# Output stored as whole tiles, and an eleven-place activation ring, in the down projection of a quantized transformer layer

## What was changed

`y` becomes [32, 128, 1024], so that one feature tile of 1,024 tokens is contiguous in DRAM. In SBUF the two token halves of a feature tile lie side by side (`row0`: c11 and c12, `row1`: c22 written beside c21), two buffers each, and one accumulating store of 512 KB adds both; a buffer's reuse waits for that one store. The ring has eleven places. Of the next segment's seven operands, a0 is loaded at step 2 of a segment, c3 at step 5, a2 and b1 at steps 13 and 14, and a4, a5, c6 in the last step (before: a0 and c3 at step 1, five in the last step). Places 9 and 10 cover the memory of the group sums, so their loads wait for the end of those. The group sums are loaded after the eighth step's weights instead of the third's, and their matmuls and splits come six steps later.

```diff
--- before.py
+++ after.py
@@ -84,7 +84,7 @@
 KIND_OF = [0] * 32 + [1] * 8 + [2] * 2 + [3]
 KIND_LAST = (31, 39, 41, 42)
 BORD = ("a0", "c3", "a2", "b1", "a4", "a5", "c6")
-NRING = 9
+NRING = 11
 
 
 WSEQ = list(range(24)) + list(range(8, 24))
@@ -117,7 +117,7 @@
     d_id = dram("ident", [128, 128], BF16, "ExternalInput")
     d_grp = dram("grp", [128, 128], BF16, "ExternalInput")
     d_msk = dram("msk", [128, 2], F32, "ExternalInput")
-    d_y = dram("y", [128, NHC, TOK], F32, "ExternalOutput")
+    d_y = dram("y", [NHC, 128, TOK], F32, "ExternalOutput")
     d_hb = dram("hb_scr", [7, 128, NPR, 512], BF16, "Internal")
     d_gs = dram("gs_scr", [4, 128, TOK], F32, "Internal")
 
@@ -197,10 +197,11 @@
         s_bf = at("b_f", 180, 256, F32)
         s_bh = at("b_h", 181, 256, BF16)
         s_bw = [at(f"b_w{i}", 181.5 + 0.5 * i, 256, BF16) for i in range(2)]
-        s_s1 = [at(f"s1_{i}", 182.5 + 2 * i, 512, F32) for i in range(2)]
-        s_s2 = [at("s2_0", 186.5, 512, F32), at("s2_1", 190.5, 512, F32)]
-        s_s4 = [at("s4_0", 188.5, 512, F32), at("s4_1", 192.5, 512, F32)]
-        s_sg11, s_sg12, s_sg21, s_sg22 = (at(f"sg{i}", 190.5 + 2 * i, 512, F32) for i in range(4))
+        s_row = [[at(f"row{r}_{i}", 182.5 + 8 * i + 4 * r, TOK, F32) for i in range(2)] for r in range(2)]
+        s_s1, s_s2 = ([s_row[r][i][:, 0:512] for i in range(2)] for r in range(2))
+        s_o12, s_s4 = ([s_row[r][i][:, 512:TOK] for i in range(2)] for r in range(2))
+        s_sg11, s_sg12, s_sg21, s_sg22 = (at(f"sg{i}", k, 512, F32) for i, k in enumerate(
+            (184.5, 192.5, 194.5, 196.5)))
         s_hao = at("hao", 198.5, 7 * 512, BF16)
         s_h11, s_h12, s_h21, s_h22, s_ht3, s_ht2, s_ht4 = (s_hao[:, i * 512:(i + 1) * 512] for i in range(7))
 
@@ -218,7 +219,6 @@
         s_dbf = at("db_f", 152.5, 512, F32)
         s_dbh = at("db_h", 154.5, 512, BF16)
         s_dbw = [at(f"db_w{i}", 178.5 + i, 512, BF16) for i in range(2)]
-        s_o12 = [at(f"o12_{i}", 194.5 + 2 * i, 512, F32) for i in range(2)]
         s_zh1, s_zh2, s_zhd, s_zl1, s_zl2, s_zld, s_zb1 = (
             at(f"zx{i}", 198.5 + i, 512, BF16) for i in range(7))
         s_zb2, s_zbd = at("zx7", 180.5, 512, BF16), at("zx8", 181.5, 512, BF16)
@@ -246,7 +246,7 @@
         t_xs, a_xs, v_xs = sem("t_xs"), sem("a_xs"), sem("v_xs")
         ld_rg, ld_dst, ld_dsc = sems("ld_rg", NRING), sems("ld_dst", 3), sems("ld_dsc", 2)
         ld_dzw, v_db, a_c = sem("ld_dzw"), sem("v_db"), sem("a_c")
-        st_o = {k: sems(f"st_{k}_", 2) for k in ("c11", "c12", "c21", "c22")}
+        st_row = [sems("st_row0_", 2), sems("st_row1_", 2)]
 
         def wslot(m, u):
             return s_wsl[GU_PLACE[m, u]] if m < NM else s_dsl[DN_PLACE[m, u]]
@@ -294,7 +294,7 @@
                 if m >= 4:
                     e.wait_ge(v_n2, m - 3)
                 e.dma_start(out=s_rr[m % 4][:],
-                            in_=d_y[:, j, t * 512:(t + 1) * 512]).then_inc(ld_rr[m % 4], 16)
+                            in_=d_y[j, :, t * 512:(t + 1) * 512]).then_inc(ld_rr[m % 4], 16)
 
 
             e.wait_ge(t_pv, 16)
@@ -343,7 +343,7 @@
                         e.wait_ge(v_w, 8 * (NM + (x - 3) // 2) + (2 if (x - 3) % 2 == 0 else 4))
                     e.dma_start(out=s_dst[x % 3][:, 0:256 * n],
                                 in_=d_dq[2 * q + i, :, 256 * p0:256 * (p0 + n)]).then_inc(ld_dst[x % 3], 16)
-                if d == 2:
+                if d == 7:
                     load_group_sums()
                 if sg == 3:
                     load_zero_weights(m)
@@ -773,9 +773,9 @@
                 if m % 2 == 0 and 2 <= m <= NM:
                     group_sum((m - 1) // 2)
                     make_t((m - 1) // 2)
-                if m == NM + 4:
+                if m == NM + 10:
                     split_sums_a()
-                if m == NM + 5:
+                if m == NM + 11:
                     split_sums_b()
 
         def prog_scalar(e):
@@ -895,7 +895,7 @@
                 if 2 <= m < NM + 2:
                     e.wait_ge(a_g if m % 2 == 0 else v_h, 4 * (pr - 1) + 1)
                 elif m >= NM + 2:
-                    e.wait_ge(st_o["c11"][m % 2], 16 * ((m - NM) // 2))
+                    e.wait_ge(st_row[0][m % 2], 16 * ((m - NM) // 2))
                 e.activation(out=s_s1[m % 2][:], in_=bk[3 * (m % 2)][:], func=AF.Identity, bias=0.0,
                              scale=1.0).then_inc(a_s, 1)
 
@@ -904,7 +904,7 @@
                 if 1 <= m <= NM:
                     e.wait_ge(a_g if m % 2 == 1 else v_h, 4 * ((m - 1) // 2) + 4)
                 elif m >= NM + 2:
-                    e.wait_ge(st_o["c21"][m % 2], 16 * ((m - NM) // 2))
+                    e.wait_ge(st_row[1][m % 2], 16 * ((m - NM) // 2))
                 e.activation(out=s_s2[m % 2 if m >= NM else 0][:], in_=bk[3 * (m % 2)][:], func=AF.Identity,
                              bias=0.0, scale=1.0).then_inc(a_s, 1)
 
@@ -913,14 +913,14 @@
                 if 1 <= m <= NM:
                     e.wait_ge(a_g if m % 2 == 1 else v_h, 4 * ((m - 1) // 2) + 2)
                 elif m >= NM + 2:
-                    e.wait_ge(st_o["c22"][m % 2], 16 * ((m - NM) // 2))
+                    e.wait_ge(st_row[1][m % 2], 16 * ((m - NM) // 2))
                 e.activation(out=s_s4[m % 2 if m >= NM else 0][:], in_=bk[3 * (m % 2)][:], func=AF.Identity,
                              bias=0.0, scale=1.0).then_inc(a_s, 1)
 
             def copy_c12(m):
                 e.wait_ge(t_p, pos("a5", m))
                 if m >= NM + 2:
-                    e.wait_ge(st_o["c12"][m % 2], 16 * ((m - NM) // 2))
+                    e.wait_ge(st_row[0][m % 2], 16 * ((m - NM) // 2))
                 e.activation(out=s_o12[m % 2][:], in_=bk[3 * (m % 2)][:], func=AF.Identity, bias=0.0,
                              scale=1.0).then_inc(a_c, 1)
 
@@ -963,9 +963,9 @@
                     silu(m // 2, s_sg12, bk[0], 3)
                 if m >= NM:
                     copy_c12(m)
-                if m == NM + 3:
+                if m == NM + 9:
                     high_parts(0)
-                if m == NM + 4:
+                if m == NM + 10:
                     high_parts(1)
 
         def prog_tensor(e):
@@ -1353,7 +1353,7 @@
             for n in range(2 * NHC):
                 t, j = n // NHC, n % NHC
                 e.wait_ge(v_r1, n + 1)
-                e.dma_start(out=d_y[:, j, t * 512:(t + 1) * 512], in_=s_r1c[n % 4][:]).then_inc(st_r1[n % 4], 16)
+                e.dma_start(out=d_y[j, :, t * 512:(t + 1) * 512], in_=s_r1c[n % 4][:]).then_inc(st_r1[n % 4], 16)
 
             def store_ha(pr):
                 e.wait_ge(v_hb, 6 * pr + 6)
@@ -1377,44 +1377,43 @@
                             in_=d_hb[hb_row[k], :, p0:p0 + n, :].rearrange("p a t -> p (a t)")).then_inc(
                                 ld_rg[x % NRING], 16)
 
-            def add_out(m, c, tile, ready, value):
-                jo, t = 2 * down(m)[1] + (c in ("c21", "c22")), c in ("c12", "c22")
-                e.wait_ge(ready, value)
-                e.dma_start(out=d_y[:, jo, t * 512:(t + 1) * 512], in_=tile[:],
-                            accum_op=ALU.add).then_inc(st_o[c][m % 2], 16)
+            def add_row(m, r):
+
+                e.wait_ge(v_c, 3 * m + (1, 3)[r])
+                if r == 0:
+                    e.wait_ge(a_c, m - NM + 1)
+                e.dma_start(out=d_y[2 * down(m)[1] + r], in_=s_row[r][m % 2][:],
+                            accum_op=ALU.add).then_inc(st_row[r][m % 2], 16)
 
             for i in range(4):
                 e.wait_ge(st_r1[i], 16 * 16)
             for pr in range(NPR - 1):
                 store_ha(pr)
-            for k in BORD[:3]:
-                load_ring(0, k)
-            for k in BORD[3:]:
+            for k in BORD:
                 load_ring(0, k)
             store_ha(NPR - 1)
 
             for m in range(NM, NST):
                 sg, q = down(m)
-                ahead = q == NQ - 1 and sg < 3
                 if m > NM:
-                    add_out(m - 1, "c21", s_s2[(m - 1) % 2], v_c, 3 * m)
-                if ahead:
-                    for k in ("a2", "b1", "a4"):
-                        load_ring(sg + 1, k)
-                add_out(m, "c11", s_s1[m % 2], v_c, 3 * m + 1)
-                if ahead:
-                    for k in ("a5", "c6"):
-                        load_ring(sg + 1, k)
-                add_out(m, "c22", s_s4[m % 2], v_c, 3 * m + 2)
-                add_out(m, "c12", s_o12[m % 2], a_c, m - NM + 1)
-                if q == 1 and sg < 3:
-                    e.wait_ge(st_gs, 16 * 4)
-                    load_ring(sg + 1, "a0")
-                    load_ring(sg + 1, "c3")
-            add_out(NST - 1, "c21", s_s2[(NST - 1) % 2], v_c, 3 * NST)
-            for c in ("c11", "c12", "c21", "c22"):
+                    add_row(m - 1, 1)
+                if sg < 3:
+                    if q == NQ - 1:
+                        for k in BORD[4:]:
+                            load_ring(sg + 1, k)
```

(15 more changed lines are left out.)

## What the kernel has to compute

```python
x = x + attn(layernorm(x), Wqkv, bqkv, Wo, bo)          # x: (4, 2048, 4096)
def ffn(x, ...):
    Wg, Wu, Wd = dequant(gate), dequant(up), dequant(down)   # (11008, 4096) twice, (4096, 11008)
    h = silu(x @ Wg.T) * (x @ Wu.T)
    return h @ Wd.T
x = x + ffn(layernorm(x), ...)
# dequant: (q - zeros[group]) * scales[group], group of 128 inputs
```

## The kernel as it stood

| | |
|---|---|
| time, median of 3 runs | 4398.15 us (4396.84 to 4402.31) |
| profiled execution | 4398.77 us, span of its slowest core (core 4) 4397.2 us |
| spans of the 8 cores | 4363.1 to 4397.2 us, granted clock 0.977 to 0.980 |
| TensorE matmul busy | 4213.6 us, 96% |
| VectorE busy | 2821.2 us, 64% |
| ScalarE busy | 588.7 us, 13% |
| down's matmuls with the ring (L1169) | x4816, first at 3216.7 us, last at 4386.6 us |
| DMA share from 3200 us on, software queue / hardware queue | 52.3% / 30.9% of 16 engines |

### Its profile

How to read it: one execution, slowest core, us unless ns; L and a number is a source line. 1 busy time by engine, 2 the same in 40 slices (tenths; PEclk the granted TensorE clock), 3 DMA queues, 4 the chain that set the end, 5 groups by cost and what they waited for, 6 DMA issues and landing times.

```text
span 4397.2 us, 54175 instructions; the slowest of 8 cores (4363.1 to 4397.2 us)
## 1 busy us (share of the span) xinstructions
PE 4213.6 (96%) x19224; PEld 1876.0 (43%) x19224; DVE 2821.2 (64%) x3225; ACT 588.7 (13%) x1008; POOL 345.3 (8%) x465
## 2 busy tenths in 40 slices
PE   6999999986999999999999999999979989999899
PEld 1444444432444444444444444444434434444344
DVE  6142001458778877778777787777856757567575
ACT  0000102341111111111111111111111111111111
POOL 0000000110000000000000000000011212222111
PEclk7999999997999999999999999999999999999999
DMA  7733444484333333323333333333397798999876
GB/s 125 126 66 68 77 77 77 127 267 133 121 107 104 124 112 117 111 103 124 113 114 114 103 122 119 113 115 103 106 259 154 159 221 162 199 189 192 203 175 125
DMA packets 153094, 585.59 MB, mean 133 GB/s; under 512 B 17344, under 2 KB 23520, under 8 KB 119040
## 3 DMA queue, kind: packets, MB, share of 16 engines
q0 software_dynamic: 66192, 232.06, 26.8%
q1 hardware_dynamic: 86640, 350.07, 25.1%
HBM read 523.73 MB, written 125.44 MB: 148 GB/s over the span
## 4 chain that ended last, share of the span: by engine, by line
PE 86%; DMA 8%; DVE 3%; issue 2%; ACT 1%; POOL 0%; SPq 0%; DVEq 0%; ACTq 0%; POOLq 0%
PE bank L1169 67%; PE bank L998 7%; PE bank L1021 5%; DMA ring<-hb_scr 3%; PE bank L1175 2%; DMA rr<-y 2%; PE bank L1059 1%; PE bank L1096 1%; PE bank L1182 1%; DMA xo<-xin 1%; DMA dstg<-dq 1%; DMA x<-xin 1%; PE bank L984 1%; PE bank L1139 1%; PE bank L981 0%
## 5 line engine op out<-in xcount | busy, mean ns | idle before, releaser
L1169 PE MATMUL bank<-t,wsl 128*128 128x512 bf16 x5504 | 1245.8, 379 | 7.0 <-DVE t L628 4.4
L1169 PE MATMUL bank<-ring,dsl 128*128 128x512 bf16 x4816 | 1071.8, 384 | 58.5 <-DMA ring<-hb_scr 39.3
L1169 PE MATMUL bank<-b,wsl 128*128 128x512 bf16 x4128 | 921.7, 380 | 0.0
L1169 PEld LDWEIGHTS bank<-t,wsl 128*128 128x128 bf16 x5504 | 538.8, 98 | 658.3 <-issue 10.6
L1169 PEld LDWEIGHTS bank<-ring,dsl 128*128 128x128 bf16 x4816 | 474.4, 99 | 645.9 <-issue 92.7
L1169 PEld LDWEIGHTS bank<-b,wsl 128*128 128x128 bf16 x4128 | 404.5, 98 | 489.0 <-issue 3.5
L429 DVE SCALAR_TENSOR_TENSOR wsl<-stg,sz 128x2048 bf16<-128x2048 uint16 x258 | 582.2, 2284 | 0.0
L659 DVE TENSOR_TENSOR s<-bank,s 128x512 f32<-128x512 f32 x150 | 103.8, 692 | 503.8 <-PE bank L1169 236.0
L998 PE MATMUL bank<-x,w_bf 128*128 128x512 bf16 x1536 | 357.3, 388 | 21.8 <-DVE x L384 16.6
L442 DVE SCALAR_TENSOR_TENSOR dsl<-dstg,dsc 128x1408 bf16<-128x1408 uint16 (+4 forms) x288 | 305.4, 1106 | 21.3 <-DMA dstg<-dq 21.3
L908 ACT ACTIVATE s<-bank 128x512 f32<-128x512 f32 x150 | 89.6, 597 | 1293.6 <-PE bank L1169 1285.5
(11 more groups left out here) (139 smaller groups left out, 2923.1 us busy)
## 6 DMA issues: line engine op xcount, KB each, us to landing
stg<-guq SPq DMA_DIRECT2D x172, 1024.0 KB, 5.9
dstg<-dq SPq DMA_DIRECT2D x96, 704.0 KB, 6.5
y<-s POOLq DMA_DIRECT2D x192, 256.0 KB, 5.3
w_bf<-wqkv POOLq DMA_DIRECT2D x40, 1024.0 KB, 8.4
hb_scr<-hao POOLq DMA_DIRECT2D x43, 896.0 KB, 4.7
ring<-hb_scr POOLq DMA_DIRECT2D x21, 1408.0 KB, 16.3
sz<-gusz SPq DMA_DIRECT2D x86, 256.0 KB, 2.6
dstg<-dq SPq DMA_DIRECT2D x32, 640.0 KB, 6.3
```

The costliest lines, as they stand in the source:

```text
L1169: last = e.matmul(out=bank[:], lhsT=wslot(m, u)[:, j * 128:(j + 1) * 128], rhs=b[:, j * 512:(j + 1) * 512], start=(start and j == 0), stop ...
```

## A guess before measuring

The prediction took TensorE's matrix products to bound the down stage, with only idle before them removable. Its terms, -13 - 27 + 2 = -38 us, gave 4360 us, range 4340 to 4384.

## Measured

Faster: a run takes 1.0% less time than it did.

The changed kernel takes 4354.68 us against 4400.23 us for the kernel before; the ratio is 0.9899, 95% interval 0.9876 to 0.9921. It is about 44 us faster by the ratio. One of the four runs of each kernel, and every run of two kernels of the experiments, had a lower granted clock on some or all of the cores: the two times above include it and the ratios leave such runs out, and of those two kernels waits are given and no time.

What follows compares the result with a forecast made beforehand.

Steps and rivals of the forecast that it cites:

- the late group sums: Down stage, near 3288 us: moving the 2 MB load away from the first weight and ring loads gains 13 us.
- eleven ring places: Down's three changes of segment: four of seven operands loaded early remove 27 of 32 us of TensorE's waiting.
- the last store: End of the kernel: the final accumulating store, twice as large and exposed, loses at most 5 us, counted as 2.
- Merged stores: Down's steps: one 512 KB store still fits the 14 us before its buffer is wanted; only 2 us lost at the end.
- The danger named: Down: long stores queue behind ring loads, ScalarE's copies hold products about 1 us in most steps; near 4425 us; slower: 0.06.
- The layout's effect on the residual's stores and reloads: Residual's stores and reloads of y: the new DRAM layout was put at nothing.

## Review

### Why the prediction came out nearly right, and which terms were off

The forecast was 38 us less, by 13 us from the late group sums, 27 us from eleven ring places, and 2 us lost at the last store. Measured were about 44 us. The main cause is the end of TensorE's waits in the down stage: with the ring alone put back to nine places and five loads in the last step the kernel took about 4382 us instead of 4354 us, and with the group sums alone loaded early again TensorE waited 5.4 us behind VectorE once more and the kernel took some 9 us more than the changed one (the intervals of these two overlap). The down stage became 45.2 us shorter on the mean of the cores (1155.6 to 1110.4 us). That the total came so near is partly luck: one term was too large, two too small, and two that were left out or put at nothing were not nothing (points 2 and 7).

1. **Eleven places (27 us of 32 us of idle): right in kind, large enough only with the clock.** TensorE's idle time from 3400 us on fell from 27.3 to 7.3 us on the mean of the cores, which is 20 us; the 32 us of the prediction were those of core 4, the core with the longest waits. From the slowest core before to the slowest after, the wait for the ring fell from 31.8 to 5.0 us, just the 27 us. The longest wait for the ring that stayed was 1 to 6 us, depending on the core.

2. **The omitted term: matmuls run slower behind a wait.** The profile before showed it. After 5.00 us of idle eleven matmuls took 4.06 us, and in steady work a twelfth of 28.65 us, 2.39 us. The granted clock was 0.62 over the first and 1.00 in steady work (core 4 before; the columns are length, busy PE and matmuls, granted clock, DMA share, GB/s):

```profile
3216.67:3220.73 4.06, 4.06 (x12) 0.62 1.00 325
3250.00:3270.00 20.00, 20.00 (x94) 1.00 1.08 200
```

Over the stretch of the first change of segment, core 4 before and core 6 after (busy PE, PEld, DVE, ACT, POOL, then granted clock, DMA share, GB/s):

```profile
3500.00:3560.00 60.00, 48.18 (x199) 20.23 (x198) 27.16 (x29) 6.57 (x11) 11.96 (x17) 0.91 0.93 235
```
```profile
3500.00:3560.00 60.00, 58.55 (x271) 26.08 (x269) 42.07 (x41) 7.65 (x13) 8.17 (x11) 1.00 0.99 236
```

The granted clock rose from 0.91 to 1.00 and the matmuls from 199 to 271, where the idle time alone (48.18 to 58.55 us busy) would give 242. The clock has two levels, 1.2 and 2.4 GHz: the Trainium skill, in "TensorE: Matmul & The Clock Gate", Part 1, says that the default is the throttled one and activity releases it; these windows agree. In the down stage this term is 9 us: it is what is left of 45.2 us after 16.3 us of idle at the early sums and 20.0 us at the changes. With nine places put back alone it was 7 us beside 16.3 us of idle. The forecast had nothing for it.

3. **Late group sums (13 us): the wait was right, the reason was half of it.** On the mean of the cores 16.3 us of TensorE's idle went, against 13 us forecast. The forecast blamed the 2 MB among the first loads. It missed that SyncE's queue stood still for 19.1 us (core 4 before):

```profile
SPq L320 <- DMA gs_scr<-gs: 19.1, 1, 19.1
```

The load of the sums (line 320) waits for their last store, which comes behind the ring loads in GpSimd's queue, and step 3's weights were issued only after it. With merged stores and the load moved behind the fourth step's weights, one step later, 2 MB and all, VectorE waited at most 1.1 us; with the load behind the third's, at a like clock, it waited 8.3 us. (That kernel also had two ring loads one and four steps earlier, which did not lengthen the wait: without this it was 9.5 us.) So the 2 MB alone make no wait. But the weights issued with them took 27 to 33 us to land before, against 7 to 11 us in the changed kernel, and by an estimate from these numbers step 3's weights would have come in time without either of the two, the standing queue or the slow landing. The Trainium skill, in "DMA: Bandwidth & Descriptors", section "Anatomy of one DMA — SWDGE (gpsimd) path", says that a DMA's semaphore wait happens on the issuing sequencer before dispatch; the 19.1 us on the queue's wait line agree.

4. **Merged stores (nothing but 2 us at the end): right beside late sums, wrong beside early ones.** With the other two parts in place, four stores of 256 KB with the old layout gave the same time within the intervals (ratios 0.9883 and 0.9892), and spans 4 us shorter on the mean of the cores, which points 5 and 7 account for. With early sums, however, merged stores cut VectorE's wait from 16.9 to 9.5 us and TensorE's from 10.9 to 5.4 us. This is part of why undoing each part alone gives only 23, 7 and 1 us of the 46 us (1155.6 to 1109.2 us) by which down became shorter: 5.5 us of the 15 us that are missing. Another 5.4 us of TensorE's wait lie between the kernel before (16.3 us) and the one with eleven places alone (10.9 us, at a slightly lower clock), and weren't separated. What of the DMA the merged stores relieve wasn't either: the software queue has 23,232 packets instead of 41,664 from 3200 us on, for the same bytes, and beside early sums step 3's weights land in 16 to 21 us instead of 20 to 32 us. The changes of segment may hold a like share, as with nine places again they cost 22.7 us and not the 27.3 us of the kernel before.

5. **The last store (at most 5 us, counted 2): about 4 us.** From the last accumulating store's issue to the end it took 8.0 to 8.3 us before and 11.9 to 12.5 us after. It does not all belong to the store. From the start of the last product matmul to the end it was 10.6 us before, 12.0 and 12.2 us in two kernels with four stores and eleven places, 13.7 us with merged stores and nine places, and 14.5 us with both (means of the cores). So 2.3 to 3 us came with the merged stores, of which the store's own landing explains about 1.2 us (4.2 and 5.4 us with the queues empty), and 1 to 1.5 us with the eleven places; why is open.

6. **The danger named (copies on ScalarE waiting for long stores, 4425 us) came and cost nearly nothing.** ScalarE did wait for the stores at the changes of segment, and TensorE hardly for ScalarE. On core 6:

```profile
ACT row L899 <- DMA y<-row: 41.3, 7, 14.2
...
ACT row L908 <- DMA y<-row: 12.7, 3, 4.3
```

Of these 54.0 us, TensorE lost under 3 us in all its waits for ScalarE. The longest landing of a store was 29.2 us on this core, but only 7 of its 128 stores took over 14 us, and the forecast's danger needed them in most of 64 steps.

7. **The layout's effect on the residual's stores and reloads (nothing): it cost about 3 us.** The 256 KB reloads of `y` ahead of the second layernorm took 3.5 to 3.6 us to landing in the three kernels with the old layout and 3.9 us in the six executions with the new one (medians over the eight cores). TensorE's wait for the layernorm's results (`PE bank L1155 <- DVE b L543`) was 31.6 to 32.5 us with the old one and 33.5 to 34.1 us with the new, and down began at 3211 to 3214 us against 3215 to 3221 us (means of the cores). In none of the three does an execution of one kind fall among the other. A kernel with the layout alone was not run, but no other part of the change acts ahead of gate and up.

The terms add up: 36 us of idle and 9 us of faster matmuls, less 4 us at the end and 3 us of a later start of down, are 38 us on the mean of the cores' spans (4380.3 to 4342.5 us). The time is that of the slowest core, and core 4 before lay 17 us above the mean, core 6 after 11 us above it; that gives the other 6 us. The forecast's own 38 us were worked out for the slowest core, so that the means give the same number is chance.

### What to carry to other kernels

Price a wait of TensorE by the idle time and by the slower matmuls behind it: here it was 36 us and 9 us. A DMA with a wait of its own stands in front of everything in its queue, so ask for each load what it waits for and which transfer is issued behind it; moving this load one place back in the queue was enough to free the weights. A change of layout acts wherever the tensor is read, too: this one gained nothing in its own stage beside late sums, and its reloads cost about 3 us two stages earlier. When parts of a change relieve the same wait, undoing them one at a time gives too little in the sum, and the part that seems worth nothing must be tried with the other one missing.

### What was not expected of the hardware

- An accumulating store of 512 KB in rows of 4 KB landed in 6.9 us in the median, and one of 256 KB in rows of 2 KB in 5.3 us; at the end of the kernel, with the queues empty, it was 5.4 and 4.2 us.
- From 3200 us to the end of the span the software queue had 23,232 packets instead of 41,664, for the same 109 MB, but the share of time that they took fell only from some 52% to 49%.
- Reloads of 256 KB in pieces of 2 KB took longer from `y` as [32, 128, 1024] (3.9 us), where the pieces of a tile lie close together, than from [128, 32, 1024] (3.5 to 3.6 us), where they lie 128 KB apart.
